# A two-layer cross-attention kernel: scores and positions as pairs of 64-row products, second-layer queries gathered, orders laid anew

## Chip, cores and metric

The kernel runs on the eight cores of one Trainium2 chip, each with 8 of the 64 batch entries; the cores exchange nothing. The metric is the device time of the slowest core in microseconds (us). A core has a matmul engine (PE, with its weight loads shown apart as PEld), a vector engine (DVE), a scalar engine (ACT), GpSimd (POOL) and a queue that issues DMAs (SP). Each runs its own list of instructions in order; they meet through semaphores.

## What is computed

Two layers follow each other, both with 16 heads of 64. x is (64, 128, 128), the context (64, 77, 128).

```
# layer 0, per batch entry
q, k, v = rope(rmsnorm(x) @ Wq), rope(rmsnorm(ctx) @ Wk), rmsnorm(ctx) @ Wv      # 4 key heads for 16
x = x + softmax(q k^T / 8 + mask) v @ Wo
x = x + (silu(n @ Wgate) * (n @ Wup)) @ Wdown,   n = rmsnorm(x)
# layer 1
q, k, v, r = x @ Wq, ctx @ Wk, ctx @ Wv, position_encoding @ Wr
ac = (q + content_bias) k^T
bd = rel_shift((q + position_bias) r^T)
ef = where(segment, (q + segment_bias) s1, (q + segment_bias) s0)
y = layernorm(softmax((ac + bd + ef) / 8 - mask) v @ Wo + x)
out = layernorm(relu(y @ W1 + b1) @ W2 + b2 + y)
```

## The kernel before, in words

One core takes its 8 entries (f, b or m in the code) through both layers. Every engine's list is written out by hand, call by call: a call such as `scores0(f, k)` waits on semaphores, issues some instructions and raises another. The same order holds in every execution. k = 0, 1 is a half of the heads; P, T, PT, AT exist once, so an entry's softmax goes through the same tiles as the one before it.

Heads stand in pairs on the partitions: chunk c holds head 2c on partitions 0 to 63 and head 2c + 1 on 64 to 127 (u = 0, 1; `half(u)`). Before the change a product contracts over all 128 partitions, with a key table that has the other head's half at zero: KT0 (layer 0, `evict_k`, L1037), KT1 (layer 1, `evict_keys`, L1087) and RB (the relative positions, `relative_positions`, on ACT at L1096, on DVE at L1634) hold each value block twice over, once per u, multiplied by `head_of`, which is one on that half and zero on the other. One product of 2 x 77 (or 2 x 108) columns then gives the scores of two heads. `position_biases` (L321) already works on 64-row halves, `weigh_values0` and `weigh_values1` on 64-column halves.

Layer 0, per entry: `project`, `transpose_q`, `transpose_k`, `scores0` (L369, two calls of four products into PSUM banks 0, 1 and 6, 7), on DVE `mask` and `row_max`, on ACT `exps`, on DVE `sums` and `weigh`, `transpose_probs` on PE with `evict_probs` on ACT, `weigh_values0`, `project_out`, and the MLP (`gate`, `up0`, `down0`). Entries overlap: while one is in its softmax, PE works on the MLP of an earlier one and on the projections of the next.

Layer 1 takes its queries from `project_q1`; `evict_q1` (DVE, L1650) writes them to QT1, whose last axis is the entry within a group of four, so the queries of one entry lie four elements apart. `positions` (L437) multiplies 32 query rows of all four entries of a group (128 stationary columns, contiguous in QT1) by a window of 108 relative positions; ACT and DVE evict each half of the result to ev, which has two buffers; SP writes them to HBM (`store_positions`, four DMAs of 216 KB a tile, L234) and reads them back skewed as BD (L242). The eviction of tile 2 waits until tile 0 is stored, since both use the first buffer. Positions 0 to 7 (first group) run on PE between the last calls of layer 0, positions 8 to 15 among the entries 1 and 2 of layer 1. POOL makes T from the segments, DVE adds BD (`add_positions`), then `scores1` (L459) with QT1 as weights and KT1 as moving operand, `add_scores`, and the softmax as above. `scores1(f + 1, 1)` must wait until the banks 6 and 7 are free of entry f's weighted values (`at_out`). `scaled_down` (DVE, L1603) scales wd once.

The chip times below are of this program; the loops around the changed products read

```python
for i in range(4):
    mm = nc.tensor.matmul(ps[:, S_BANKS[2 * k + i // 2], (i % 2) * 2 * C:(i % 2 + 1) * 2 * C],
                          QT1[f // GB][:, 4 * k + i, :, f % GB],
                          KT1[:, 4 * k + i, f % KB, :, :].rearrange("p u c -> p (u c)"), start=True, stop=True)
```

## Time and profile before

| what | value |
|---|---|
| median of 3 runs | 330.59 us (330.29 to 347.06) |
| the profiled execution | 329.97 us |
| span of its slowest core (core 4) | 328.2 us |
| spans of the eight cores | 323.3 to 328.2 us |
| instructions of PE | 2048 matmuls and 2048 weight loads |
| DMA | 26.20 MB, 80 GB/s in the mean |

The profile is of the slowest core. A busy share is the time in which an engine has an instruction under way; matmuls overlap each other, so the distance from one start to the next is the better measure of their cost. The chain of waits follows the work that ended last back to the start, from each instruction to what released it. Stages, from the order of the calls: start and the first entries of layer 0 to about 66 us, the rest of layer 0 to about 150, the first group of positions to 165, the last MLPs of layer 0 and the first scores of layer 1 to 205, the second group of positions to 230, entries 3 to 7 of layer 1 to 305, and the end.

### The profile page before, as it was taken

To read this page: it belongs to the slowest core of one execution; us is meant where nothing else is said; L and a number is where in the kernel's file an instruction comes from. 1 tells how busy PE (TensorE), PEld (TensorE's weight loads), DVE (VectorE), ACT (ScalarE), POOL (GpSimd) and SP (SyncE) were. 2 spreads that over 40 slices of the span, in tenths; PEclk is the share of its full clock that TensorE was granted. 3 is DMA by queue.
4 is the path that set the end of the run, shared out by engine and by line. 5 is a ranking of instruction groups with operands and counts; after the bars stand their busy time and mean duration, and the time that the engine had idled before them with its cause. 6 is when DMAs were issued, how large, how long until landed. Compare 5 with 4: busy or idle time off the path is not lost.

```text
span 328.2 us, 5770 instructions; the slowest of 8 cores (323.3 to 328.2 us)
## 1 busy us (share of the span) xinstructions
PE 291.2 (89%) x2048; PEld 251.2 (77%) x2048; DVE 230.8 (70%) x440; ACT 212.3 (65%) x594; POOL 117.7 (36%) x115
## 2 busy tenths in 40 slices
PE   0578998799989898989999999999989999998973
PEld 0367495676969685878988998989978888977872
DVE  1667739478878889676775788484668597676854
ACT  3469679697857776576463166636867678675851
POOL 0546305534341703663006350510347045244121
PEclk9959589799999999999999999999999999999999
DMA  6997100100003700000556303044440303000000
GB/s 143 276 307 202 27 0 0 32 3 24 14 0 106 224 16 8 2 1 10 217 218 212 108 0 108 1 162 165 143 178 0 108 8 118 0 10 0 10 8 25
DMA packets 14932, 26.20 MB, mean 80 GB/s; under 512 B 5507, under 2 KB 10680, under 8 KB 14776
## 3 DMA queue, kind: packets, MB, share of 16 engines
q1 hardware_dynamic: 14904, 25.84, 24.4%
q8 instruction: 16, 0.26, 0.3%
q14 instruction: 12, 0.10, 0.1%
HBM read 16.54 MB, written 9.29 MB: 79 GB/s over the span
## 4 chain that ended last, share of the span: by engine, by line
PE 59%; DVE 18%; ACT 13%; issue 6%; DMA 2%; POOL 1%; SPq 1%; POOLq 0%; DVEq 0%; ACTq 0%
PE ps L463 8%; ACT P L1071 7%; PE ps L443 6%; PE ps L380 5%; PE ps L395 5%; PE ps L387 4%; PE ps L479 4%; PE ps L373 4%; PE ps L433 4%; DVE MX L1515 3%; DVE RS L1520 2%; PE ps L318 2%; PE ps L365 2%; DVE P L1527 2%; PE ps L423 2%
## 5 line engine op out<-in xcount | busy, mean ns | idle before, releaser
L1071 ACT ACTIVATE P<-P,MX 128x77 f32<-128x77 f32 x256 | 68.7, 351 | 9.4 <-DVE MX L1515 9.3
L1027 ACT COPY PT<-ps 77x512 f32<-77x512 f32 x64 | 35.3, 585 | 22.1 <-PE ps L380 21.9
L380 PE MATMUL ps<-ident,P 128*77 128x128 f32 x256 | 36.6, 279 | 5.9 <-DVE P L1527 5.8
L380 PEld LDWEIGHTS ps<-ident,P 128*77 128x77 f32 x256 | 29.8, 150 | 12.3 <-DVE P L1527 10.3
L1520 DVE TENSOR_REDUCE RS<-P 128x8 f32<-128x616 f32 x32 | 25.3, 790 | 17.4 <-ACT P L1071 17.1
L395 PEld LDWEIGHTS ps<-wo,AT 128*128 128x128 f32 x256 | 31.6, 192 | 3.9 <-ACT HNT L1060 1.6
L395 PE MATMUL ps<-wo,AT 128*128 128x128 f32 x256 | 33.7, 277 | 0.8 <-ACT HNT L1060 0.8
L2130 POOL TENSOR_TENSOR T<-segf,DS 128x1232 f32<-128x1232 f32 x8 | 18.6, 2330 | 41.9 <-DVE DS L1678 26.3
L2076 POOL TENSOR_TENSOR T<-QE,rope_q 128x1024 f32<-128x1024 f32 x7 | 18.0, 2565 | 40.7 <-ACT QE L1078 40.7
L1527 DVE TENSOR_TENSOR P<-P,RS 128x616 f32<-128x616 f32 x32 | 27.9, 871 | 0.8
L1515 DVE TENSOR_REDUCE MX<-P 128x8 f32<-128x616 f32 x32 | 25.4, 794 | 0.9
L1031 ACT COPY AT<-ps 128x512 f32<-128x512 f32 x32 | 18.6, 587 | 9.9 <-PE ps L479 5.1
L2140 POOL TENSOR_TENSOR rs<-ve,halfneg 128x1 f32<-128x1 f32 x16 | 10.0, 622 | 37.3 <-DVE ve L1703 34.2
L1509 DVE TENSOR_TENSOR P<-ps,MK 128x616 f32<-128x616 f32 x16 | 12.7, 797 | 14.1 <-PE ps L373 13.7
L2136 POOL TENSOR_TENSOR BD<-BD,WM 128x1232 f32<-128x1232 f32 x8 | 20.7, 2589 | 1.4 <-DMA BD<-bd_scratch 1.2
L373 PE MATMUL ps<-KT,QT 128*128 128x154 f32 x128 | 20.5, 306 | 0.6 <-ACT KT L1042 0.6
L387 PE MATMUL ps<-PT,VA 77*64 77x512 f32 x64 | 18.7, 673 | 1.7 <-ACT PT L1027 1.6
L1671 DVE TENSOR_TENSOR P<-ps,T 128x616 f32<-128x616 f32 x16 | 12.7, 797 | 10.2 <-PE ps L463 10.1
L373 PEld LDWEIGHTS ps<-KT,QT 128*128 128x128 f32 x128 | 18.4, 197 | 1.9 <-ACT KT L1042 1.4
L1048 ACT COPY QT<-ps 128x512 f32<-128x512 f32 x16 | 9.4, 588 | 13.7 <-PE ps L365 13.7
L1127 ACT COPY ev<-ps 128x432 f32<-128x432 f32 x16 | 8.2, 518 | 14.4 <-PE ps L443 14.3
L365 PEld LDWEIGHTS ps<-ident,T 128*128 128x128 f32 x64 | 8.7, 165 | 10.8 <-issue 6.9
(156 smaller groups left out, 699.6 us busy)
## 6 DMA issues: line engine op xcount, KB each, us to landing
bd_scratch<-ev SPq DMA_DIRECT2D x32, 216.0 KB, 2.5
BD<-bd_scratch SPq DMA_DIRECT2D x8, 848.5 KB, 4.5
w_scratch<-BD SPq DMA_DIRECT2D x1, 1648.0 KB, 5.9
wo<-in_wo_dram SPq DMA_DIRECT2D x2, 512.0 KB, 7.7
WM<-w_scratch SPq DMA_DIRECT2D x1, 616.0 KB, 5.0
P<-in_wq_dram SPq DMA_DIRECT2D x2, 256.0 KB, 4.6
XT<-in_xT_dram SPq DMA_DIRECT2D x8, 64.0 KB
XC<-in_x_dram SPq DMA_DIRECT2D x8, 64.0 KB
```

The lines of the kernel that those rows point to most:

```text
L373: mm = nc.tensor.matmul(ps[:, S_BANKS[2 * k + i // 2], (i % 2) * 2 * C:(i % 2 + 1) * 2 * C], QT0[:, 4 * k + i, :], KT0[:, k, :, :].rearran ...
L380: mm = nc.tensor.transpose(ps[0:C, S_BANKS[n], (slot % 4) * S:(slot % 4 + 1) * S], P[:, slot, :], ident[:, :])
L387: mm = nc.tensor.matmul(ps[half(u), k, :], VA0[m % 2][:, 2 * k + u, :], PT[:, 8 * k + u:8 * k + 8:2, :], start=True, stop=True)
L395: mm = nc.tensor.matmul(ps[:, 5 if s is a else 4, 0:H], AT[:, c, :], (wo0 if s is a else t["wo1"])[:, c, :], start=(c == 0), stop=(c == CC ...
L443: mm = nc.tensor.matmul(ps[:, banks[i // 2], (i % 2) * 2 * CW:(i % 2 + 1) * 2 * CW], QT1[group][:, 4 * k + i, GS * tile:GS * (tile + 1), : ...
L463: mm = nc.tensor.matmul(ps[:, S_BANKS[2 * k + i // 2], (i % 2) * 2 * C:(i % 2 + 1) * 2 * C], QT1[f // GB][:, 4 * k + i, :, f % GB], KT1[:, ...
L1027: nc.scalar.copy(PT[:, 4 * n:4 * n + 4, :], ps[0:C, S_BANKS[n], :].rearrange("c (n q) -> c n q", n=4)).then_inc(s["pt_out"], 1)
L1071: last = nc.scalar.activation(P[:, n, :], P[:, n, :], ACT.Exp, bias=MX[:, n:n + 1])
L1515: nc.vector.tensor_reduce(MX[:, 8 * k:8 * k + 8], P[:, 8 * k:8 * k + 8, :], AX.X, ALU.max, negate=True).then_inc(s["s_max"], 1)
L1520: nc.vector.tensor_reduce(RS[:, h], P[:, h, :], AX.X, ALU.add).then_inc(s["sum_ready"], 1)
L1527: nc.vector.tensor_tensor(P[:, h, :], P[:, h, :], bcast_last(RS[:, h], C), ALU.mult).then_inc(s["p_normed"], 1)
L2136: nc.gpsimd.tensor_tensor(BD[f % 2][:, :, 0:C], BD[f % 2][:, :, 0:C], WM[:, :, :], ALU.add).then_inc(e["bd_masked"], 1)
```

## The change

Scores and positions are computed as pairs of 64-row products: for each chunk, u = 0 and u = 1 have a product of 77 (or 108) columns of their own, on partitions 0 to 63 and 64 to 127, into two different PSUM banks. KT0, KT1 and RB lose their second block, so their evictions write once instead of twice; `head_of` and `se0_of` are gone. Heads now come in the order (k, u, i), which the uses of PT, DW and WT follow. A new call on ACT, `gather_queries`, copies the queries of one entry from QT1 to a contiguous tile QC (two buffers), and `scores1` waits for it (`qc_out`) in place of `q_out`. All calls on PE, ACT, DVE and POOL stand in new orders; SP's list is unchanged. The diff, cut to its core and to the stretches of the orders that matter below:

```diff
-        KT1 = sb("KT1", [128, CC, KB, 2, C])
+        KT1 = sb("KT1", [128, CC, KB, C])
...
-        RB, PB = sb("RB", [128, CC, 2, J]), part(QT1b, CC * H + NH * D, [CC, JW])
+        RB, PB = sb("RB", [128, CC, J]), part(QT1b, CC * H + NH * D, [CC, JW])
...
+        QC = two("QC", [128, CC, S])
...
-                    mm = nc.tensor.matmul(ps[:, S_BANKS[2 * k + i // 2], (i % 2) * 2 * C:(i % 2 + 1) * 2 * C], QT0[:, 4 * k + i, :],
-                                          KT0[:, k, :, :].rearrange("p u c -> p (u c)"), start=True, stop=True)
+                    for u in range(2):
+                        mm = nc.tensor.matmul(ps[:, S_BANKS[2 * k + u], i * C:(i + 1) * C], QT0[half(u), 4 * k + i, :],
+                                              KT0[half(u), k, :], start=True, stop=True)
                 mm.then_inc(a["s_ready"], 1)
...
-                    mm = nc.tensor.matmul(ps[:, banks[i // 2], (i % 2) * 2 * CW:(i % 2 + 1) * 2 * CW],
-                                          QT1[group][:, 4 * k + i, GS * tile:GS * (tile + 1), :].rearrange("p s b -> p (s b)"),
-                                          RB[:, 4 * k + i, :, window(tile)], start=True, stop=True)
+                    for u in range(2):
+                        mm = nc.tensor.matmul(ps[:, banks[u], i * CW:(i + 1) * CW],
+                                              QT1[group][half(u), 4 * k + i, GS * tile:GS * (tile + 1), :].rearrange("p s b -> p (s b)"),
+                                              RB[half(u), 4 * k + i, window(tile)], start=True, stop=True)
...
-                pe.wait_ge(e["q_out"], 2 * f + k + 1)
+                pe.wait_ge(e["qc_out"], 2 * f + k + 1)
                 pe.wait_ge(g["key_out"], KEY_PIECES * (f // 2) + 2 * k + 2)
                 for i in range(4):
-                    mm = nc.tensor.matmul(ps[:, S_BANKS[2 * k + i // 2], (i % 2) * 2 * C:(i % 2 + 1) * 2 * C],
-                                          QT1[f // GB][:, 4 * k + i, :, f % GB],
-                                          KT1[:, 4 * k + i, f % KB, :, :].rearrange("p u c -> p (u c)"), start=True, stop=True)
+                    for u in range(2):
+                        mm = nc.tensor.matmul(ps[:, S_BANKS[2 * k + u], i * C:(i + 1) * C], QC[f % 2][half(u), 4 * k + i, :],
+                                              KT1[half(u), 4 * k + i, f % KB, :], start=True, stop=True)
                 mm.then_inc(e["s_ready"], 1)
 
...
-                                              PT[:, 2 * (4 * k + i) + u, :], start=True, stop=True)
+                                              PT[:, 8 * k + 4 * u + i, :], start=True, stop=True)
...
             pe.wait_ge(e["q_out"], 8)
             positions(0, (4, 5))
             pe.wait_ge(a["kt_out"], 8)
             positions(1, (3, 2))
             pe.wait_ge(a["at_out"], 14)
             scores0(7, 0)
+            transpose_q(7, 1)
             pe.wait_ge(e["bd_out_dve"], 1)
             pe.wait_ge(e["bd_out_act"], 1)
             positions(2, (4, 5))
+            pe.wait_ge(e["bd_out_dve"], 2)
             pe.wait_ge(e["bd_out_act"], 2)
-            pe.wait_ge(e["bd_out_dve"], 2)
             positions(3, (3, 2))
-            scores0(7, 1)
             pe.wait_ge(e["bd_out_act"], 3)
             pe.wait_ge(e["bd_out_dve"], 3)
             positions(4, (4, 5))
-            pe.wait_ge(e["bd_out_act"], 4)
+            scores0(7, 1)
             pe.wait_ge(e["bd_out_dve"], 4)
             positions(5, (3, 2))
             pe.wait_ge(e["bd_out_dve"], 5)
@@ -735,47 +726,46 @@
             pe.wait_ge(e["bd_out_act"], 6)
             positions(7, (3, 2))
...
             positions(12, (4, 3))
-            transpose_probs(1, 3, e)
             pe.wait_ge(e["pt_out"], 7)
             weigh_values1(1, 0)
+            rows_out(2)
             pe.wait_ge(e["bd_out_act"], 13)
             pe.wait_ge(e["bd_out_dve"], 13)
             positions(13, (4, 3))
             weigh_values1(1, 1)
-            transpose_normed1(0)
             pe.wait_ge(e["bd_out_act"], 14)
             pe.wait_ge(e["bd_out_dve"], 14)
             positions(14, (4, 3))
             pe.wait_ge(e["at_out"], 4)
             scores1(2, 1)
-            rows_out(2)
+            transpose_probs(2, 0, e)
             pe.wait_ge(e["bd_out_act"], 15)
             pe.wait_ge(e["bd_out_dve"], 15)
             positions(15, (4, 3))
-            transpose_probs(2, 0, e)
...
                 act.wait_ge(a["kt_ready"], f + 1)
-                if f == 0:
-                    act.wait_ge(g["head_ready"], 2)
-                for u in range(2):
-                    last = nc.scalar.activation(KT0[:, :, u, :], ps[:, 2, 0:2 * C].rearrange("p (k c) -> p k c", k=2), ACT.Copy,
-                                                scale=head_of[:, u:u + 1])
-                last.then_inc(a["kt_out"], 1)
+                nc.scalar.copy(KT0[:, :, :], ps[:, 2, 0:2 * C].rearrange("p (k c) -> p k c", k=2)).then_inc(a["kt_out"], 1)
...
-                for u in range(2):
-                    last = nc.scalar.activation(KT1[:, 2 * j:2 * j + 2, slots, u, :],
-                                                ps[:, bank, 0:4 * C].rearrange("p (k b c) -> p k b c", k=2, b=2), ACT.Copy,
-                                                scale=head_of[:, u:u + 1])
-                last.then_inc(g["key_out"], 1)
+                nc.scalar.copy(KT1[:, 2 * j:2 * j + 2, slots, :],
+                               ps[:, bank, 0:4 * C].rearrange("p (k b c) -> p k b c", k=2, b=2)).then_inc(g["key_out"], 1)
...
-                    for u in range(2):
-                        last = nc.scalar.activation(RB[:, c, u, :], ps[:, 3 + c2 % 3, k * J:(k + 1) * J], ACT.Identity,
-                                                    scale=head_of[:, u:u + 1], bias=se0_of[:, u, c:c + 1])
+                    last = nc.scalar.activation(RB[:, c, :], ps[:, 3 + c2 % 3, k * J:(k + 1) * J], ACT.Identity, bias=se0[:, c:c + 1])
...
+            def gather_queries(f, k):
+
+                act.wait_ge(e["q_out"], 2 * f + k + 1)
+                nc.scalar.copy(QC[f % 2][:, 4 * k:4 * k + 4, :], QT1[f // GB][:, 4 * k:4 * k + 4, :, f % GB]).then_inc(e["qc_out"], 1)
...
-            evict_q(0, 0)
             evict_q(0, 1)
             split_high(1)
             evict_kv(0)
             evict_qt(0, 0)
+            evict_k(0)
+            act.wait_ge(g["rb_out"], 1)
             position_products(0)
+            relative_positions(1)
+            position_products(1)
             evict_qt(0, 1)
-            evict_k(0)
-            context_high(1)
-            position_products(1)
-            split_high(2)
-            relative_positions(1)
             evict_kv(1)
             exps(0, 0, a)
...
@@ -1423,63 +1420,68 @@
             exps(4, 0, e)
             exps(4, 1, e)
             evict_normed1(2)
+            gather_queries(5, 1)
             evict_values(4, 1)
             exps(4, 2, e)
+            relu(2)
             exps(4, 3, e)
-            relu(2)
             evict_probs(4, 0, e)
+            gather_queries(6, 0)
+            evict_keys(3, 0, 5)
             evict_probs(4, 1, e)
-            evict_keys(3, 0, 5)
+            gather_queries(6, 1)
+            evict_keys(3, 1, 3)
+            evict_keys(3, 2, 5)
...
-                    for u in range(2):
-                        last = nc.vector.tensor_scalar(RB[:, c, u, :], ps[:, 3 + c2 % 3, k * J:(k + 1) * J],
-                                                       se0[:, c:c + 1], head_of[:, u:u + 1], ALU.add, ALU.mult)
+                    last = nc.vector.tensor_scalar(RB[:, c, :], ps[:, 3 + c2 % 3, k * J:(k + 1) * J], se0[:, c:c + 1], None, ALU.add)
...
             sums(0, 0, a)
             weigh(0, 0, a)
+            mean_squares(2)
             sums(0, 1, a)
+            scaled_down()
             weigh(0, 1, a)
             rope_sin(1)
-            mean_squares(2)
             rope(1)
```

## Rows read from the trace of the kernel before

**Rows 1.** The page: busy us of each engine; its chain of waits by engine.
```profile
PE 291.2 (89%) x2048; PEld 251.2 (77%) x2048; DVE 230.8 (70%) x440; ACT 212.3 (65%) x594; POOL 117.7 (36%) x115
...
PE 59%; DVE 18%; ACT 13%; issue 6%; DMA 2%; POOL 1%; SPq 1%; POOLq 0%; DVEq 0%; ACTq 0%
```

**Rows 2.** Chain of waits by line: 66:151, 151:165, 165:205, 205:230, 230:305 us.
```profile
by line: PE ps L387 8.4%; PE ps L373 8.3%; ACT P L1071 8.2%; PE ps L433 6.6%; PE ps L380 5.1%; PE ps L423 4.6%; PE ps L395 4.2%; issue 4.1%; DVE MX L1515 3.8%; DVE P L1509 3.6%; PE ps L365 3.4%; DVE T L1546 2.9%; DVE P L1527 2.9%; DVE RS L1
by line: PE ps L443 62.7%; PE ps L373 14.9%; ACT P L1071 6.8%; DVE RS L1520 5.8%; PE ps L365 5.5%; ACT ev L1127 3.7%; issue 0.7%
by line: PE ps L433 18.4%; PE ps L395 10.5%; PE ps L380 9.5%; PE ps L463 9.4%; PE ps L414 6.7%; PE ps L423 6.7%; PE ps L408 6.7%; ACT P L1071 5.3%; PE ps L387 5.0%; PE ps L479 4.7%; PE ps L85 2.7%; DVE P L1527 2.0%; DVE RS L1520 2.0%; DVE M
by line: PE ps L443 36.6%; PE ps L463 15.6%; PE ps L479 8.2%; PE ps L395 6.3%; issue 6.1%; DVE T L1665 5.7%; ACT P L1071 4.0%; PE ps L380 3.5%; DVE RS L1520 3.2%; DVE ev L1659 3.0%; DVE P L1527 2.8%; ACT PT L1027 2.4%; PE ps L485 1.0%; PE p
by line: PE ps L463 24.6%; PE ps L479 10.5%; PE ps L380 8.3%; PE ps L395 7.5%; ACT P L1071 7.0%; PE ps L498 4.8%; issue 3.8%; PE ps L492 3.7%; DVE MX L1515 3.2%; PE ps L318 3.1%; DVE P L1527 2.9%; PE ps L85 2.2%; DVE P L1671 2.2%; DVE RS L1
```

**Rows 3.** Table by stretch, 230:305: PE, PEld, DVE, ACT, POOL busy (instructions), PEclk, DMA.
```profile
230.00:305.00 75.00, 71.26 (x561) 64.53 (x561) 54.16 (x117) 53.11 (x154) 30.08 (x24) 1.00 0.18 62
```

**Rows 4.** Timeline of PE, merged: start, us, engine, line, operation, tiles, shapes, count.
```profile
154.51 1.21 PE L373 MATMUL ps<-KT,QT 128*128 128x154 f32 x8
155.56 3.08 PE L443 MATMUL ps<-RB,QT1a 128*128 128x216 f32 x16
187.11 2.03 PE L463 MATMUL ps<-KT,QT1a 128*128 128x154 f32 x8
```

**Rows 5.** Groups by line, weight loads: busy us, mean ns, idle before.
```profile
L373 PEld LDWEIGHTS ps<-KT,QT 128*128 128x128 f32 x128 | 18.4, 197 | 1.9 <-ACT KT L1042 1.4 <-issue 0.2
L463 PEld LDWEIGHTS ps<-KT,QT1a 128*128 128x128 f32 x64 | 15.6, 327 | 0.2 <-ACT AT L1031 0.2
```

**Rows 6.** Timeline around one position_biases call (L329), from narrow windows.
```profile
81.62 0.29 PE L373 MATMUL ps<-KT,QT 128*128 128x154 f32 x1
81.84 0.19 PEld L329 LDWEIGHTS ps<-QT1b,ones 64*128 64x128 f32 x2 [0.16 <-issue]
81.84 0.30 PEld L329 LDWEIGHTS ps<-QT1b,ones 64*128 64x128 f32 x4 [0.16 <-issue]
82.30 0.52 PE L329 MATMUL ps<-QT1b,ones 64*128 64x206 f32 x4
82.74 0.19 PEld L373 LDWEIGHTS ps<-KT,QT 128*128 128x128 f32 x1 [0.25 <-issue]
```

**Rows 7.** Timeline of the first positions' eviction and store; last, its DMAs' landing.
```profile
154.72 0.61 DVE L1659 COPY ev<-ps 128x432 f32<-128x432 f32 x1 [0.85 <-PE ps L443]
155.79 9.90 SPq L234 DMA_DIRECT2D bd_scratch<-ev  x12
161.19 0.52 ACT L1127 COPY ev<-ps 128x432 f32<-128x432 f32 x1 [1.77 <-PE ps L443]
165.27 0.80 DVE L1527 TENSOR_TENSOR P<-P,RS 128x616 f32<-128x616 f32 x1
...
DMA to landing us min/median/max: 2.2/2.5/4.0
```

**Rows 8.** Pieces of the chain of waits at the start: start, us, what, count.
```profile
17.77 1.67 DVE RB L1642 x4
21.27 0.58 ACT KT L1042 x2
30.88 0.81 ACT KT L1091 x2
32.33 1.65 ACT RB L1104 x4
50.92 2.58 DVE wd L1605
```

**Rows 9.** Groups by line: two passes near the new copy, busy us and mean ns.
```profile
L1023 ACT ACTIVATE wq_high<-QT1b 128x1024 fp32r<-128x1024 f32 x1 | 1.1, 1055 | 0.0
L1652 DVE TENSOR_TENSOR QT1b<-ps,cbs 128x512 f32<-128x512 f32 x8 | 8.6, 1093 | 2.5 <-PE ps L433 2.5
```

More of the change, by code:

```diff
@@ L386, in weigh_values0 @@
                 for u in range(2):
[L387 removed]
+                    mm = nc.tensor.matmul(ps[half(u), k, :], VA0[m % 2][:, 2 * k + u, :], PT[:, 8 * k + 4 * u:8 * k + 4 * u + 4, :],
                                           start=True, stop=True)
@@ L821, in _ @@
             positions(11, (4, 3))
-            values(2, 0)
+            pe.wait_ge(e["pt_out"], 6)
+            scores1(2, 0)
+            transpose_normed1(0)
             transpose_probs(1, 2, e)
+            transpose_probs(1, 3, e)
             pe.wait_ge(e["bd_out_dve"], 12)
@@ L858, in _ @@
             transpose_probs(2, 2, e)
-            down1(0)
-            project_out(1, 1, e)
+            pe.wait_ge(e["pt_out"], 10)
+            scores1(3, 0)
             transpose_probs(2, 3, e)
@@ L1208, in _ @@
             evict_probs(1, 2, a)
+            evict_keys(1, 0, 4)
+            split_high(3)
             evict_probs(1, 3, a)
+            context_high(1)
             evict_attn(1, 0, a)
             evict_qt(2, 0)
-            evict_keys(1, 0, 4)
+            evict_keys(1, 1, 5)
+            evict_k(2)
+            evict_attn(1, 1, a)
+            normed(0)
             evict_qt(2, 1)
-            evict_attn(1, 1, a)
-            evict_k(2)
-            evict_keys(1, 1, 5)
-            normed(0)
+            evict_keys(1, 2, 4)
             split_high(4)
-            evict_keys(1, 2, 4)
             evict_keys(1, 3, 5)
+            evict_normed(0)
             exps(2, 0, a)
             exps(2, 1, a)
-            evict_normed(0)
             evict_q(3, 0)
@@ L1351, in _ @@
             evict_x1(6)
+            gather_queries(1, 0)
             normed(7)
@@ L1395, in _ @@
+            evict_values(2, 1)
+            relu(0)
             evict_probs(2, 1, e)
-            exps(2, 2, e)
-            evict_values(2, 1)
-            exps(2, 3, e)
-            relu(0)
             evict_keys(2, 0, 5)
-            evict_keys(2, 1, 3)
             evict_probs(2, 2, e)
             evict_probs(2, 3, e)
+            gather_queries(3, 1)
+            gather_queries(4, 0)
             evict_attn(2, 0, e)
+            evict_keys(2, 1, 3)
             evict_keys(2, 2, 5)
+            exps(3, 0, e)
@@ L1406, in _ @@
             evict_attn(2, 1, e)
-            exps(3, 0, e)
+            evict_values(3, 0)
+            gather_queries(4, 1)
+            gather_queries(5, 0)
             evict_normed1(1)
+            evict_values(3, 1)
             evict_keys(2, 3, 3)
             exps(3, 1, e)
-            evict_values(3, 0)
+            exps(3, 2, e)
+            exps(3, 3, e)
             relu(1)
-            exps(3, 2, e)
-            evict_values(3, 1)
-            exps(3, 3, e)
             evict_probs(3, 0, e)
@@ L1495, in constants @@
                 nc.vector.memset(ones[:, :], 1.0).then_inc(a["consts"], 1)
-                nc.vector.memset(head_of[:, :], 0.0).then_inc(g["head_ready"], 1)
-                dve.wait_ge(g["head_ready"], 1)
-                for u in range(2):
-                    last = nc.vector.memset(head_of[half(u), u:u + 1], 1.0)
-                last.then_inc(g["head_ready"], 1)
             def mask(f, k):
@@ L1621, in small_terms @@
                 nc.vector.tensor_scalar(cbs[:, :], cb, SCALE, None, ALU.mult)
-                dve.wait_ge(g["head_ready"], 2)
-                for u in range(2):
-                    nc.vector.tensor_scalar(se0_of[:, u, :], se0, head_of[:, u:u + 1], None, ALU.mult)
                 nc.vector.tensor_tensor(dpb[:, :], pb, cb, ALU.subtract)
@@ L1822, in _ @@
             weigh(5, 0, a)
-            mean_squares(7)
-            sums(5, 1, a)
-            gate_times(3)
-            weigh(5, 1, a)
-            rope_sin(6)
-            residual0(4)
-            rope(6)
-            up_times(3)
+            sums(5, 1, a)
+            rope_sin(6)
+            weigh(5, 1, a)
+            rope(6)
+            gate_times(3)
+            residual0(4)
+            up_times(3)
+            mean_squares(7)
             mean_mlp(4)
```

689 lines of the change are left out of this document (339 added, 350 removed).

## The prediction

> **What bounds the kernel.** I read the busy shares first [rows 1]. PE is busy 291 of 328 us and has 59% of the chain of waits; DVE (18%) and ACT (13%) come far behind. But that chain is a mean, so I read it by stretch [rows 2]. Adding the PE entries that each line lists gives PE's part at least: 41% in the first layer (66 to 151 us), 83% while the first positions are made (151 to 165), 80% from there to 205, 71% from 205 to 230, 65% from 230 to 305. L463, the second layer's scores, alone is 24.6% of the last stretch, 18.5 us, which is all ten of its calls there at 1.9 us each. So that stretch has its scores on the path in full. From 230 to 305 ACT is busy 53 and DVE 54 of 75 us, so both have room, and the granted clock is 1.00, the 2.4 GHz level [rows 3]. PE's time per product is therefore the thing to work out.
>
> **What one call costs now.** A float32 product shows as two matmuls and two weight loads; a call has four products, eight matmuls. Eight matmuls of L373 (first-layer scores, 154 columns) take 1.21 us with the last one's own 0.29: (1.21 - 0.29)/7 = 0.131 apart. L443 (positions, 216 columns): (3.08 - 0.35)/15 = 0.182. L463 (154 columns, as L373): (2.03 - 0.40)/7 = 0.233 [rows 4]. The last is slow through its weights: its load takes 327 ns, where L373's takes 197 [rows 5], because the queries of one batch lie four elements apart in QT1. So a call costs 8 x 0.131 = 1.05 us (scores0), 8 x 0.182 = 1.46 (positions), 8 x 0.233 = 1.87 (scores1).
>
> **What one call costs after.** Each 154-column product becomes two 64-row products of 77 columns, u = 0 and 1. The trace has such pairs: L329, the position biases, 64 rows by 206 columns. Two of its loads together take 0.19 us, as one does, and four take 0.30: the halves load side by side and the next pair starts 0.30 - 0.19 = 0.11 later. Its last two pairs of matmuls take 0.52, so they start about 0.18 apart, the price of one 206-column matmul: the halves also stream side by side [rows 6]. A pair of 77 columns needs only half of 0.131 = 0.065 to stream (108 columns: 0.091), so the loads set the pace: 8 x 0.11 = 0.88 per call.
>
> To this comes a change of mode on both sides. The last L373 matmul before L329 starts at 81.62 and would free its place at 81.75; the first L329 load starts at 81.84, 0.09 later. On the way back the last pair starts at 82.48, is through at 82.65, and the next load starts at 82.74: 0.09 again [rows 6]. The load behind the gap is not hidden either (0.11). A call alone between full products takes 0.09 + 0.88 + 0.065 + 0.09 + 0.11 = 1.24 us (positions 1.26); a block of n calls about 0.88n + 0.36.
>
> The Trainium skill has a rule that speaks against this (TensorE: Matmul & The Clock Gate, Part 3, "The mechanism"): a weight load overlaps a running matmul only where it goes to another row group. Taken so, a pair could not load under its own halves' products, a slot would be 0.11 + 0.065 instead of 0.11, and a call alone 1.69. L329's pairs, 0.18 apart and not 0.28, disagree; what it would give is rival three.
>
> **The sum, by stretch** (from the new order on PE):
> - 0 to 66 us: six scores0 calls stand alone, 1.24 - 1.05 = +0.19 each: +1.1, charged in full.
> - 66 to 151: four alone, +0.8; scores0(4) is one block of two, 2.12 against 2.10; scores0(3) surrounds position_biases(3), so three groups share one mode and about 0.35 is saved. +0.4, by 41%: +0.2.
> - 151 to 165: eight positions calls and two scores0 were 8 x 1.46 + 2 x 1.05 = 13.8 us; as two blocks (3 and 7 calls) 10 x 0.88 + 0.72 = 9.5. The 4.3 don't all arrive: tile 2 is evicted into ev's first buffer, which must have been stored. Tile 0 was evicted by 155.3; the first store was issued at 155.79, four issues take 2.4 us (twelve lasted 9.9 with their gaps), and a store lands 2.5 us after issue, so the buffer was free at about 160.7, just ahead of the eviction at 161.19 that needed it [rows 7]. Ended 1.1 us earlier, tile 0 frees the buffer at 159.6. ACT's exps(7, 1) stand behind that eviction (done 160.8) and need 1.1, DVE's sums and weigh 1.8 more: 163.7, where weigh(7, 0) ended at about 166.1. I take -2.5 instead of 4.3 x 83% = 3.6.
> - 165 to 205: three scores1 calls alone, 3 x (1.24 - 1.87) = -1.9; by 80%: -1.5.
> - 205 to 230: one scores1 alone (-0.6), six positions alone (6 x -0.20 = -1.2), two pairs positions plus scores1 (2.14 against 3.33, -1.2 each): -4.2; by 71%: -3.0.
> - 230 to 305: ten scores1 alone, -6.3; by 65%: -4.1.
> PE in all: -9.8.
>
> Tables without zero blocks. Of pairs of instructions one is left, with the same output size each: relative_positions on DVE 1.67 to 0.83, on ACT 1.65 to 0.83, evict_k 0.58 to 0.29, evict_keys 0.81 to 0.40. One of each stands on the chain at the start [rows 8]: -0.8 - 0.8 - 0.3 - 0.4 = -2.3. The further 7 evict_k and 15 evict_keys are ACT time off the path; I count only those in layer 1 against the gather. The small head_of work is under 0.3 us.
>
> scaled_down. It took 2.58 us on the chain at 50.92 for 128x512 elements [rows 8]; it now stands ahead of weigh(0, 1), near 33 us, where the chain runs through ACT. Either nothing comes of it (it delays that weigh as much) or all: -2.6 to 0, middle -1.3.
>
> gather_queries, new: 16 copies of 128x512 on ACT, read four elements apart. Bounds: half of ACT's copy of 1024 elements, 0.53 us; or DVE's pass over 128x512 with the same stride, 1.09 [rows 9]. The nearer is the same engine: 0.6, 9.6 us in all; evict_keys in layer 1 gives back 8 x 0.4 = 3.2. ACT has about 6.5% of the chain from 165 on (5.3, 6.4 and 7.0% in the lines of [rows 2]): +0.4; at 1.09 +0.9. The new wait is scores1 on qc_out instead of q_out: behind it stand all later products on PE. It costs nothing as long as the gathers run before the previous batch's exps end, which the order on ACT gives them; one that is late puts its 0.6 us on the path.
>
> Orders. SP's program and POOL's work are unchanged; loads still follow x_split and squared, and POOL only gets its turns in another order. On ACT position_products(0) now waits for rb_out, with evict_qt(0, 1) queued behind it, but context_high(1) and split_high(2) have left their places ahead of the first exps. I set the rest of the new orders at nothing, with 4 us to either side.
>
> Sum: -9.8 - 2.3 - 1.3 + 0.4 = -13.0. The profiled execution took 329.97 us (span 328.2 and 1.8 around it); the median of the runs is 330.59, 0.6 above. 330.0 - 13.0 = **317 us**.
>
> **Rivals.**
> 1. The relief is half eaten by latency (0.20). A batch of layer 1 also hands P, PT and the banks from engine to engine; with PE shorter, DVE and ACT, at 54 and 53 of then 69 us, are waited for more. For it: 29% to 35% of the chain from 205 on is not listed as PE. Half of 1.5 + 3.0 + 4.1 lost, and nothing from scaled_down: 317 + 4.3 + 1.3 = 322.6.
> 2. The new orders put work late (0.08): one microsecond for each of the five batches between 66 and 151 on top of rival 1 would give 327.6. The chain there is 41% PE, so who stands behind whom matters; nothing in the rows says it happens.
> 3. Loads not hidden under the own half's products (0.03). A call alone is 0.09 + 8 x 0.175 + 0.2 = 1.69: scores0 +0.64, scores1 -0.18, positions (0.20 a slot) +0.43. By stretch +3.8, +2.1, +2.0, -0.4, +1.4, -1.2 = +7.7, less 3.2 for the rest: 334.5.
> 4. Slower: the two halves' loads go one after the other once products are shorter than loads (0.05). A call is 16 x 0.11 + 0.36 = 2.12: scores0 +1.07, positions +0.66, scores1 +0.25. By stretch +6.4, +3.5, +3.7, +0.6, +3.8, +1.6 = +19.6, less 3.2: 346. It decides from about 1.5 us a call on. Against it: loads 0.19 us for two.
> 5. More than forecast (0.02): every PE saving counts in full and the orders help: 308.
>
> **Chances.** The forecast, 311 to 322, has 0.62. The range 309 to 326 takes in rival 1, full PE savings (3.8 more), the ends of scaled_down and the gather, and most of the 4 us of order; it leaves out rivals 2 to 5, 0.18. Within 2% of 330.6 is 324.0 to 337.2, about what a measurement tells from no change. Faster: 0.62 + 0.02 + two thirds of rival 1 = 0.77; same: 0.07 + 0.08 + 0.03 = 0.18; slower 0.05.
>
> **What would show it.** Two scores matmuls starting together, 0.11 us between pairs, 0.09 us gaps at their ends, loads under 0.2 us where L463 had 0.33; the calls at about 1.0 us; the eviction of tile 2 waiting for a store; the first exps 1 to 2 us earlier; gathers of about 0.6 us; the distance between batches of layer 1 near 13.8 us (five in 75 us are 15 now). Wrong would make it: pairs that don't start together, exps or sums late behind a gather, or PE gaps grown by what the products lost.

## The result and the profile after

The changed kernel takes **304.27 us** (median; 302.71 to 305.34), 0.9208 of the time before, 95% interval 0.9157 to 0.9259. That is 26 us less, where 13 were forecast: 317, with a range down to 309. Some executions are disturbed and take some per cent longer; the ratios here leave them out and the medians don't, so for m1_dve and m4_back below go by the ratio.

The page of the changed kernel (slowest core, span 302.7 us): busy times, granted clock in 40 slices, chain of waits.

```profile
PE 270.4 (89%) x2432; PEld 225.6 (75%) x2432; DVE 225.5 (74%) x431; ACT 215.8 (71%) x582; POOL 116.9 (39%) x115
...
PEclk9955999999999999999999999999999999999999
...
PE 55%; ACT 20%; DVE 14%; issue 6%; POOL 2%; DMA 1%; SPq 1%; POOLq 0%; DVEq 0%; ACTq 0%
```

Against [rows 1], PE is busy 21 us less in a span that is 25.5 us shorter. Its share is 89% as before. That fits a PE whose savings come off the span in full, but doesn't show it; the experiments do. The granted clock is the second thing to see. This is the same line of the kernel before:

```profile
PEclk9959589799999999999999999999999999999999
```

Before, the clock drops again in the fifth, sixth and eighth slice (33 to 66 us); after, it is full from the fifth slice on. The slowest core sets the time, and before, it ran at 0.50 from 34 to 43 us, longer at a stretch than any other core there: its span of 328.2 stands 4 us above the median of the eight cores. From before to after that median falls by 23.5 us.

One scores call of the changed kernel, from narrow windows (PE, then the weight loads):

```profile
125.62 1.12 PE L373 MATMUL ps<-KT,QT 64*128 64x77 f32 x16
126.67 0.66 PE L364 MATMUL ps<-ident,T 128*128 128x128 f32 x4
...
125.62 0.97 PEld L373 LDWEIGHTS ps<-KT,QT 64*128 64x128 f32 x16
126.67 0.31 PEld L364 LDWEIGHTS ps<-ident,T 128*128 128x128 f32 x3
```

From its first load to the next call's it takes 1.05 us. Groups by line (columns as in [rows 5]):

```profile
L465 PEld LDWEIGHTS ps<-KT,QC 64*128 64x128 f32 x256 | 15.5, 187 | 3.6 <-ACT PT L1016 1.5 <-issue 1.0 <-ACT AT L1020 0.7
L1121 ACT COPY QC<-QT1b 128x512 f32<-128x512 f32 x8 | 9.2, 1163 | 0.0
L1121 ACT COPY QC<-QT1a 128x512 f32<-128x512 f32 x8 | 9.1, 1134 | 0.0
L1075 ACT COPY KT<-ps 128x308 f32<-128x308 f32 x16 | 6.6, 436 | 0.0
L1602 DVE TENSOR_SCALAR wd<-wd 128x512 f32<-128x512 f32 x1 | 0.4, 374 | 0.0
```

The scores' loads take 187 ns where [rows 5] had 327. A gather takes 1.13 to 1.16 us, twice the forecast. scaled_down takes 0.37 us, where [rows 8] had 2.58.

**An account of PE.** I gave each matmul its distance to the next start at the full clock as its slot, 0.1 us or so to a change of mode (between products of 128 rows and of 64), and called the rest waiting (slowest core). Slots 264.7 before and 240.7 after; mode changes 6.0 and 12.5; waits, a slower clock among them, 43.1 and 36.4. PE's work fell by 24.0 - 6.5 = 17.5 us and its waits by 6.7, together 24.2 of the 25.5.

### The profile page after: what moved, and what is told of

Its sections match the earlier page's. It is cut to its first block, busy times and chain, and to the rows that moved or that the text cites. A ratio compares the mean times of both kernels' runs of the same rounds, so it can differ in the third digit from the quotient of the medians.

```text
span 302.7 us, 6499 instructions; the slowest of 8 cores (299.9 to 302.7 us)
## 1 busy us (share of the span) xinstructions
PE 270.4 (89%) x2432; PEld 225.6 (75%) x2432; DVE 225.5 (74%) x431; ACT 215.8 (71%) x582; POOL 116.9 (39%) x115
## 4 chain that ended last, share of the span: by engine, by line
PE 55%; ACT 20%; DVE 14%; issue 6%; POOL 2%; DMA 1%; SPq 1%; POOLq 0%; DVEq 0%; ACTq 0%
ACT P L1056 9%; PE ps L380 6%; PE ps L395 5%; PE ps L465 4%; PE ps L373 4%; PE ps L433 4%; PE ps L387 4%; PE ps L480 4%; PE ps L444 3%; PE ps L364 3%; ACT QC L1121 3%; ACT QE L1063 3%; PE ps L85 2%; DVE RS L1517 2%; PE ps L423 2%
## 5 line engine op out<-in xcount | busy, mean ns | idle before, releaser
L1016 ACT COPY PT<-ps 77x512 f32<-77x512 f32 x64 | 35.8, 589 | 15.7 <-PE ps L380 15.6
L380 PEld LDWEIGHTS ps<-ident,P 128*77 128x77 f32 x256 | 29.1, 148 | 11.8 <-DVE P L1524 8.6
L2120 POOL TENSOR_TENSOR T<-segf,DS 128x1232 f32<-128x1232 f32 x8 | 19.9, 2487 | 26.6 <-DVE DS L1669 25.2
L1524 DVE TENSOR_TENSOR P<-P,RS 128x616 f32<-128x616 f32 x32 | 26.2, 818 | 0.8
L2130 POOL TENSOR_TENSOR rs<-ve,halfneg 128x1 f32<-128x1 f32 x16 | 9.0, 562 | 38.0 <-DVE ve L1694 35.6
L1506 DVE TENSOR_TENSOR P<-ps,MK 128x616 f32<-128x616 f32 x16 | 12.8, 799 | 10.3 <-PE ps L373 9.9
L373 PE MATMUL ps<-KT,QT 64*128 64x77 f32 x256 | 19.3, 296 | 0.2 <-ACT QT L1033 0.2
L373 PEld LDWEIGHTS ps<-KT,QT 64*128 64x128 f32 x256 | 17.1, 204 | 3.0 <-issue 1.9
L465 PE MATMUL ps<-KT,QC 64*128 64x77 f32 x256 | 17.8, 279 | 1.3 <-ACT PT L1016 1.0
L465 PEld LDWEIGHTS ps<-KT,QC 64*128 64x128 f32 x256 | 15.5, 187 | 3.6 <-ACT PT L1016 1.5
L2077 POOL TENSOR_TENSOR KA<-KS,rope_k 77x256 f32<-77x256 f32 x8 | 8.3, 1038 | 25.1 <-ACT VA L1069 25.1
L387 PE MATMUL ps<-PT,VA 77*64 77x512 f32 x64 | 17.1, 615 | 0.1
```

The costliest lines, as they stand in the source:

```text
L373: mm = nc.tensor.matmul(ps[:, S_BANKS[2 * k + u], i * C:(i + 1) * C], QT0[half(u), 4 * k + i, :], KT0[half(u), k, :], start=True, stop=True)
L380: mm = nc.tensor.transpose(ps[0:C, S_BANKS[n], (slot % 4) * S:(slot % 4 + 1) * S], P[:, slot, :], ident[:, :])
L387: mm = nc.tensor.matmul(ps[half(u), k, :], VA0[m % 2][:, 2 * k + u, :], PT[:, 8 * k + 4 * u:8 * k + 4 * u + 4, :], start=True, stop=True)
L465: mm = nc.tensor.matmul(ps[:, S_BANKS[2 * k + u], i * C:(i + 1) * C], QC[f % 2][half(u), 4 * k + i, :], KT1[half(u), 4 * k + i, f % KB, :] ...
L1016: nc.scalar.copy(PT[:, 4 * n:4 * n + 4, :], ps[0:C, S_BANKS[n], :].rearrange("c (n q) -> c n q", n=4)).then_inc(s["pt_out"], 1)
L1524: nc.vector.tensor_tensor(P[:, h, :], P[:, h, :], bcast_last(RS[:, h], C), ALU.mult).then_inc(s["p_normed"], 1)
```

## The experiments

Their order: which part brings the time, what PE's work is worth, where the old orders lose, what the other terms cost. "Span" is the median of the eight cores' spans in the profiled execution; "low clock" is (1 - granted clock) summed over each us from 20 to 296 us, the mean of the cores. Where the start is the same, spans differ by up to 1 us by chance. Each ratio is to executions of the kernel before that ran beside the kernel's own, so where ratio and us disagree, go by the ratio.

| kernel | us | ratio [95%] | span | low clock |
|---|---|---|---|---|
| before | 330.44 | 1 | 324.0 | 4.8 |
| changed | 304.27 | 0.9208 [0.9157, 0.9259] | 300.5 | 0.6 |
| e1_orders | 326.03 | 0.9911 [0.9878, 0.9944] | 323.4 | 1.3 |
| e2_products | 320.29 | 0.9730 [0.9704, 0.9755] | 316.9 | 7.2 |
| e3_no_gather | 320.41 | 0.9739 [0.9690, 0.9787] | 316.6 | 4.5 |
| e4_scores1_twice | 317.64 | 0.9644 [0.9611, 0.9678] | 313.7 | 0.6 |
| e5_scores0_twice | 315.12 | 0.9593 [0.9538, 0.9648] | 312.7 | 0.0 |
| e6_halves_in_turn | 319.93 | 0.9739 [0.9691, 0.9787] | 317.5 | 0.0 |
| h1_new_then_old | 315.78 | 0.9605 [0.9577, 0.9634] | 312.5 | 4.9 |
| h2_old_then_new | 309.16 | 0.9401 [0.9374, 0.9429] | 306.0 | 4.1 |
| g_after | 302.14 | 0.9190 [0.9153, 0.9227] | 298.8 | 0.1 |
| g_e2 | 315.16 | 0.9593 [0.9559, 0.9627] | 312.2 | 7.1 |
| m1_dve | 317.04 | 0.9518 [0.9471, 0.9565] | 310.3 | 3.6 |
| m2_act | 314.85 | 0.9549 [0.9510, 0.9588] | 310.8 | 3.9 |
| m3_both | 314.71 | 0.9548 [0.9511, 0.9586] | 310.4 | 3.8 |
| m4_back | 317.93 | 0.9453 [0.9403, 0.9503] | 308.1 | 3.9 |
| f1_filled | 308.58 | 0.9396 [0.9350, 0.9441] | 305.9 | 0.5 |
| t_tables_twice | 311.38 | 0.9473 [0.9432, 0.9514] | 306.6 | 3.0 |
| s_scaled_late | 304.70 | 0.9267 [0.9225, 0.9309] | 301.5 | 1.7 |
| f2_before_filled | 329.51 | 0.9997 [0.9959, 1.0035] | 322.9 | 3.2 |

### Orders alone, products alone

e1 keeps the products and tables of before (no QC, no gathers) and takes the new orders. e2 takes products, tables and gathers, and keeps the orders of before, each gather put in beside the ACT calls that surround it in the changed kernel.

```diff
 # e1                                        # e2
-scores, positions: pairs of 64 rows         -all lists in their new orders
+scores, positions: 2 x 77 columns, zeros    +all lists as before, gathers put in
```

> The kernel before with the new orders on all engines, but with its own products, tables with zero blocks and strided queries; no gather. Theory A (PE's time counts in full; the trace of after shows its slots 24.0 us fewer, mode changes 6.5 us more, and PE waits 6.7 us fewer, nearly all between 24 and 66 us): the orders alone bring those waits only, 330.4 - 6 = 324 us. Theory B (PE's saving counts by its share of the chain, -9.8 as predicted, and the orders brought the other 13 us): 317 us.

> The products, tables and the gather of the kernel after in the orders of before; each gather stands on ACT behind the same call as in the kernel after. Theory A: 304.3 + 6 = 310 us. Theory B: 317 to 320 us. If products and orders only work together, e1 and this one together save clearly less than 26 us.

Orders alone bring 3 us, products alone 9, both 26. Each theory missed one of the two runs: A wanted 310 for e2, B wanted 317 for e1. What holds is the last sentence, that the two save clearly less by themselves. Fourteen of the 26 exist only where both are together, so neither part has a price of its own.

### What PE's work is worth under the new orders

```diff
 # e3: scores1 without the gather
-            gather_queries(...)                          # all 16
-   QC[f % 2][half(u), 4 * k + i, :]
+   QT1[f // GB][half(u), 4 * k + i, :, f % GB]
 # e4 (scores1), e5 (scores0)
-                for i in range(4):
+                for i in [0, 1, 2, 3] * 2:
 # e6, in scores0, positions, scores1
-                for i in range(4):
-                    for u in range(2):
+                for u in range(2):
+                    for i in range(4):
```

> The kernel after without the gather: scores1 reads its queries four elements apart from QT1, as before, in pairs of 64 rows. Each pair slot is then set by the strided load, about 0.23 us for 0.11, +0.98 us a call, 15.7 us in 16 calls; ACT loses 16 copies. Theory A (in full): 304.3 + 15 = 319 us. Theory B (by the listed PE share of the chain, 0.65 to 0.8): +11, 315 us. A third: if ACT's copies cost as much as the loads they replace, no change, 304 to 306.

> The kernel after with each call of scores1 doing its eight products twice over into the same places: +8 slots of 0.11 us, 0.88 us a call, 14.1 us on PE in 16 calls, nothing else changed. Theory A: nearly all of it shows, 304.3 + 13 = 317 us. Theory B (by the chain's PE share, about 0.65 to 0.7): +9.5, 314 us. If PE has been relieved so far that others are the bound, +5 or less.

> The changed kernel with the products of scores0 (first layer) issued twice into the same places; nothing else changes. PE gets 0.88 us more in each of 16 calls, 14.1 us, all of it in layer 0. Theory (under the new orders PE's work counts nearly in full, in layer 0 as scores1 showed it for layer 1): 304.3 + 12 to 14 = 316 to 318. Rival (the share by which the prediction weighted PE before, 41% between 66 and 151 us, in full before that and 83% after, still holds in layer 0): 6 calls in full 5.3, 8 calls by 41% 2.9, 2 calls by 83% 1.5, in all +9.7: 314. Rival (layer 0 is bound by its handovers, not PE): less than +6, below 310.

> The changed kernel with the two loops around the changed products exchanged: u outside, i inside, in scores0, positions and scores1. The same 64-row products, but the four of one half are issued in a row, then the four of the other; nothing else changes. Theory (the gain of the pairs is that two products in neighbouring places of the list lie on different halves and load and stream side by side): a call takes 16 x 0.11 + 0.36 = 2.12 us in place of 1.24, so 48 calls add 0.88 each = 42 us of PE; with PE's slope near 1 the time is about 304 + 35 to 42 = 339 to 346, above the kernel before (330). Rival (the order of the products doesn't matter, the halves find each other anyway): 304, the same as the changed kernel. Between: if only the loads are serial and the next load hides under the product of the same half, 0.07 to 0.09 a product, 304 + 15 to 25.

Calls of scores1 last 2.02 us in e3 (1.05 with the gather; median distance to the next call): 16 x 0.97 = 15.6 us of PE for 16.1 of span. That ratio flatters PE a little: six cores of e3 also ran at 0.50 for some us near 270 to 283 us, which is 2.8 of its low clock. e4 adds 14.3 and the span 13.2. e5 adds 16 x 0.89 = 14.3, the span 12.2. Its time, 315.1, stands between the theory's 316 and the first rival's 314, so the stretch has to decide. Between entries 2 and 7 of layer 0 e5 loses 7.7 of the 8.9 us put in there: 86%, where the prediction had weighted this stretch at 41%. The rivals that let scores0 count by its share, or hardly at all, fall.

e3 shows one thing more, in its groups by line:

```profile
L465 PEld LDWEIGHTS ps<-KT,QT1a 64*128 64x128 f32 x128 | 15.6, 324 | 1.0 <-issue 0.5 <-ACT AT L1020 0.4
```

A load of strided queries takes as long with 64 rows as with 128, 0.32 us. Without the gather, pairs bring scores1 nothing (2.02 a call, 1.87 before).

In e6 a call is neither the 1.05 of the pairs nor the 2.12 expected (PE, then loads):

```profile
184.72 1.62 PE L465 MATMUL ps<-KT,QC 64*128 64x77 f32 x16
...
184.72 1.48 PEld L465 LDWEIGHTS ps<-KT,QC 64*128 64x128 f32 x16
```

1.55 us to the next call, by turns 0.11 and 0.06 apart. 32 x 0.50 + 16 x 0.53 = 24.5 us more PE, 17 more span. The order of the products matters, so pairs do run side by side; one half's own loads cost 0.085 a product in the mean, not 0.11. That size was wrong, and the time missed its range, 339 to 346; it lies in the range for a case in between, 319 to 329.

### Where the old orders lose

h1 runs the new orders up to the first entry of layer 1 and the old ones from there; h2 the reverse. g_after and g_e2 keep all lists and let the gathers copy contiguous data of the same size, so their scores are of other data.

```diff
 # g_after, g_e2
-   nc.scalar.copy(QC[...], QT1[f // GB][:, 4 * k:4 * k + 4, :, f % GB])
+   nc.scalar.copy(QC[...], ctxT[...])          # 512 contiguous elements
```

> The products of the kernel after; all lists in the new orders up to the first entry of layer 1 (PE to project_q1(7, 1), ACT to evict_values(0, 1), DVE to evict_q1(7, 0), POOL to masked_positions(2)), in the orders of before from there on. In the runs so far the new products in old orders reach the first add_scores 4 us and the end 16 us later than the kernel after. Theory C (the old lists lose where the products got shortest, in layer 1): 304 + 12 = 316 us. Rival D (a bad start is carried to the end): 304 to 307 us.

> The reverse: products of the kernel after, old orders up to the first entry of layer 1, new ones from there. Theory C: 304 + 4.5 = 308.5 us; with the run before it, the two losses add up to the 16 us of the old orders. Rival D: 316 to 320 us.

> The kernel after, where the 16 copies of gather_queries read 512 consecutive elements of the context in place of the entry's strided queries (so the second layer's scores are of other queries): the copy should fall from 1.15 to about 0.6 us, ACT has 9 us less, 6 to 7 of them in layer 1. Theory A (PE sets the time under the new orders, ACT has room): 303 to 304.5 us. Rival E (the copies stand on the path, as ACT's 20% of the chain says): 297 to 300 us.

> The same in the old orders (new products, old orders, copies without the stride; the second layer's scores are of other queries). Rival E (in the old orders it is the copies, put among exps and evictions, that make DVE and PE wait): 320.3 falls by 6 to 9, to 311 to 314 us. Theory C (the lists as a whole are laid for longer products): 317 to 320 us.

Of the 16.4 us of span between e2 and the changed kernel, the old layer 1 costs 12.0 (h1) and the old layer 0 5.5 (h2), as theory C had it. The gather without its stride, in g_after's groups by line:

```profile
L1121 ACT COPY QC<-ctxT 128x512 f32<-128x512 f32 x16 | 9.8, 626 | 0.0
```

It took 0.63 us; that gives e2 back 4.5 us by the ratio (4.7 of span), between what the two views expected, and the changed kernel nothing that its time resolves (span -1.7). With the shorter copies old and new orders stand 13.4 us of span apart instead of 16.4, so the old lists feel the gather's length more.

Where h1 goes over to the old lists, 4.6 us go within one entry. Its waits from 193 to 206 us, DVE's and then PE's (line, waited for, total, times, longest):

```profile
DVE RS L1518 <- ACT P L1057: 5.3, 1, 5.3
...
PE ps L444 <- DVE ev L1651: 2.5, 1, 2.5
PE ps L444 <- ACT ev L1116: 1.4, 2, 1.2
```

exps(1, 3) stand on ACT behind two evictions of probabilities and two gathers; DVE's sums wait for them; evict_positions(10) is queued behind the sums; PE waits 2.5 us for that. Four kernels move these calls:

```diff
 # m1 (DVE, from h1)            # m2 (ACT, from h1)             # m4 (ACT, from the changed kernel)
+evict_positions(10, 3)          exps(1, 2, e)                  -exps(1, 3, e)
 sums(1, 1, e)                  +evict_positions_late(9, 3)      evict_positions(10, 4)
-evict_positions(10, 3)         +evict_positions(9, 5)           evict_probs(1, 0, e)
                                +exps(1, 3, e)                   gather_queries(2, 1)
 # m3: m1 and m2                 evict_probs(1, 0, e)            evict_probs(1, 1, e)
                                 gather_queries(2, 1)            gather_queries(3, 0)
                                 ...                            +exps(1, 3, e)
```

> The kernel that goes over to the orders of before at the first entry of layer 1 (315.8), with one call moved on DVE: evict_positions(10) stands one place earlier, ahead of sums(1, 1). Theory (a call queued behind a wait of 5.3 us holds PE up): the tile's products end at 199.1 and its eviction starts then instead of at 201.8, so PE's wait of 2.46 us ahead of the next positions goes: 315.8 - 2.4 = 313.4. Rival (the late exps themselves are what holds the entry up, and PE only waits at another place): 315.8.

> The same kernel (315.8) with the calls of ACT between exps(1, 2) and exps(1, 3) in the changed kernel's order: exps(1, 3) stand behind the two evictions of positions 9 and ahead of evict_probs(1, 0), gather(2, 1), evict_probs(1, 1) and gather(3, 0); DVE's list stays. Theory (the late exps hold up DVE's sums and all that is queued behind them): sums(1, 1) start some 3 us earlier, evict_positions(10) is no longer late, and the entry gets back 3 to 4.6 us: 311 to 313. Rival (the evictions of probabilities and the gathers are then late by the 1.1 us of the exps, which hold up PE's transposes and scores1): -1 to +1, 315 to 317.

> Both moves. Theory: the loss of this place, 4.6 us, goes in full and the later ones (2 to 4 entries on, 7 us) stay: 311.2. If the two moves free the same wait, as m2 alone; if what is won is waited for again at the end, 315.

> The changed kernel (304.3) with one call moved on ACT: exps(1, 3) stand where the order of before has them, behind evict_positions(10), evict_probs(1, 0), gather(2, 1), evict_probs(1, 1) and gather(3, 0). Theory (late exps hold up DVE's sums and what is queued there): the exps end about 3.5 us later (0.5 + 2 x 0.6 + 2 x 1.15 = 4.0 less the gaps), and PE, which has no room under these orders, gets 2 to 4 us later: 306 to 308. Rival (the handovers have that much room): 304.3.

m1 to m3 give back 1.7 to 2.2 us of span each, the two moves together no more than one; m2 had been expected to give 3 to 4.6, m3 4.6. In m1 PE's wait of 2.5 us shrinks to 1.4 or less, yet seven of eight cores still fall to 0.50 near 200 us. With exps(1, 3) early PE waits 2.2 us at another call, scores1 behind ACT's eviction of probabilities (m3's waits of PE, same stretch):

```profile
PE ps L465 <- ACT PT L1017: 2.2, 1, 2.2
```

So at this place the old lists have late calls one behind the other, and mending one uncovers the next. The reverse is plain: in the changed kernel the one call moved back costs 7.6 us, twice what was expected, and none of it comes back by the end. Waits of m4, 193 to 212 us, then its table by stretch (columns as in [rows 3]):

```profile
DVE RS L1517 <- ACT P L1056: 5.2, 1, 5.2
...
PE ps L444 <- DVE ev L1650: 5.1, 1, 5.1
```

```profile
198.00:203.90 5.90, 0.84 (x5) 0.27 (x3) 1.78 (x5) 4.05 (x9) 0.00 (x0) 0.87 0.28 113
203.90:208.90 5.00, 5.00 (x39) 4.86 (x40) 3.93 (x6) 0.79 (x2) 4.00 (x2) 0.50 0.22 87
208.90:214.00 5.10, 5.10 (x71) 4.27 (x71) 2.08 (x4) 4.54 (x13) 0.13 (x1) 0.98 0.24 93
```

PE's wait grew by 4.7 us, the span by 7.6. Behind the wait the granted clock is 0.50, the 1.2 GHz level, on all eight cores. f1 tells the two apart: it is m4 with PE kept at work through the wait.

```diff
 # f1, in values, ahead of the wait
-                product_of_parts(nc, ps[0:C, 5, :], ...)
+                for _ in range(7 if (f, k) == (2, 0) else 1):
+                    mm = product_of_parts(nc, ps[0:C, 5, :], ...)
```

> The kernel with exps(1, 3) moved back (m4: 311 to 312, span 308.1 against 300.5 of the changed kernel), with the products of values(2, 0), which stand ahead of PE's wait of 5.06 us, issued seven times over into the same place instead of once, 6 x 0.7 = 4.2 us more; nothing else changes. The wait for the eviction remains, but PE works through most of it. Theory (behind the wait PE runs at its lower clock, 0.50 for some 6 to 7 us, and that costs up to 3.4 us beside the wait's own 4.7): 3 us come back, span 305, time 308 to 309, with no stretch at 0.50. Rival (the wait alone costs; the lower clock is hidden): as m4, 311 to 312.

The same stretches of f1:

```profile
198.00:203.90 5.90, 5.23 (x25) 3.20 (x24) 1.45 (x4) 4.38 (x9) 0.00 (x0) 1.00 0.32 131
203.90:208.90 5.00, 4.66 (x67) 4.32 (x69) 4.97 (x8) 2.25 (x5) 3.67 (x2) 1.00 0.15 60
```

The clock stays at 1.00, PE gets 67 matmuls done where m4 had 39, and 2.2 us of span come back (2.7 from the first mask on, as f1 began 0.5 later). Of m4's 7.6 us the lower clock thus cost some 2.7 and the wait the rest. e2, g_e2, e3, h1 and m1 to m4 all show such stretches in layer 1 (e2 loses 4.4 of its 7.2 there); the changed kernel has none between 30 and 296 us on any core. That a wait turns into a lower clock is shown at this one place; for the others there are only the rows of the clock.

### The other terms

t_tables_twice evicts KT0, KT1 and RB twice, once of the two into a spare place. s_scaled_late puts scaled_down back behind weigh(1, 0). f2 is the kernel before, with products that nobody needs ahead of a wait of PE near 52 us.

```diff
 # t, at each of the four evictions
+   for u in range(2):
+       last = nc.scalar.copy(KT0b[:, :, u, :], ...)
 # f2, in project_keys
-                for k in range(2):
+                for k in [0, 1] * (4 if (pair, j) == (1, 0) else 1):
```

> The changed kernel with the evictions of the tables KT0, KT1 and RB each done twice, the second time into a spare place (as many passes as the kernel before made); nothing else changes. Theory of the prediction (one of each stands on the chain at the start): 304.3 + 0.8 + 0.8 + 0.3 + 0.4 = 306.6, and ACT's further 22 evictions (7 x 0.29, 15 x 0.44 = 8.6 us) add nothing. Rival (they are hidden): 304.3, within 0.2%. Rival (ACT's time counts too under the new orders): up to 304.3 + 11 = 315.

> The changed kernel with scaled_down on DVE back in its old place in DVE's list, behind weigh(1, 0); nothing else changes. Theory of the prediction: it stands on the chain there for what it takes, 0 to +2.6 us: 304.3 to 306.9. It took 2.58 us in that place before and 0.37 in its new place. Rival: it costs more than its own length, because PE falls to its lower clock in the gap (the kernel before had a stretch at 0.5 near 55 to 61 us, the changed one none there): +3 to +6, 307 to 310, with that stretch back in the granted clock.

> The kernel before with the products of project_keys(1, 0), which stand ahead of a wait of 1.9 to 2.2 us near 52 us, issued four times over into the same place instead of once, about 1.8 us more of PE's work; nothing else changes. Theory (the stretch at 0.50 from 54 to 61 us comes from that wait and the short ones ahead of it, and costs up to 1.7 to 3.4 us): it goes, and the kernel gets 1 to 3 us faster, 326 to 328, though PE does more. Rival (the clock had fallen before that wait, or the slow stretch is hidden behind DVE and ACT): no change, 329 to 330.

Tables twice cost 6.1 us of span, 2.8 of them by the second entry's mask, 4.5 by the fourth's, nothing more in layer 0 and 1.7 in layer 1. Low-clock stretches near 25 and 62 us came with it (low clock 3.0). So 311.4 lies between the theory's 306.6 and the second rival's 315: the 2.3 us of the prediction fit the start alone. How much of the rest is ACT's own time and how much the clock was not told apart.

scaled_down late costs nothing that can be told from chance (0.2 us from the first mask on), and the slow stretch near 55 us doesn't return. f2's theory missed by the time, which stayed (0.9997). The stretch near 55 to 61 us is gone from every core, and the span's median fell by 1.2 us; but the slowest core spent 31 to 43 us at 0.50, as the slowest core of the kernel before had done at 34 to 43, and it sets the time. So f2 prices that one stretch at about 1 us, hardly more than chance. What the low clock before 45 us costs, which f2 left as it was, is not shown.

No kernel of the series beat the changed one by more than its interval.

## Why the prediction was wrong, by its steps

**The step that failed: "I set the rest of the new orders at nothing, with 4 us to either side".** With the same products, old and new orders are 17 us apart (e2 against the changed kernel). 317 us described the new products under the old orders: e2 took 320.3, close to rival 1's 322.6. That nearness is partly luck, as e2 lost 4.5 us to the gather's stride (g_e2), where the sum had 0.4 for the whole gather. Rival 1's mechanism, PE waiting more for DVE and ACT, is seen under the old lists at the one place that was opened (h1), with the clock on top. Rival 5, 308 with a chance of 0.02, came nearest: PE savings count nearly in full and the orders help. The measured 304.3 lies below it still.

**The weights by the chain went wrong with it.** Unweighted, the prediction's PE terms are +1.1 + 0.4 - 4.3 - 1.9 - 4.2 - 6.3 = -15.2; the account says -17.5. The sizes were near. Weighting them down to -9.8 was wrong: the shares of [rows 2] say what PE held up in a given order of the lists, and the change replaced the order. Under the new one PE's work counts 0.85 to 0.92 (e5, e4), 1.03 in e3 with a lower clock in it, 0.7 in e6.

**Call costs** held. A pair slot of 0.11 us, gaps of 0.09, 0.187 us a load and 1.05 us a call show; the prediction's 1.24 counts the gap ahead and the unhidden load, 0.20, with it. Rivals 3 and 4 fall with that.

**The clock** has no term in the sum. I read it for 230 to 305 us alone [rows 3], where it is 1.00, and not for the start, nor asked what shorter products would do to it. It is a likely second reason why products under the old orders give so little: e2's low clock is 7.2 us against 4.8 before. f1 shows such a cost in m4 alone, not in e2.

**Tables** were put at -2.3; taken back they cost 6.1 of span (0.9473 against 0.9208 in time). Only instructions on the chain were counted. The entries behind the start were delayed too, by ACT's passes off the chain, by the lower clock that came with them, or by both.

**scaled_down**, 0 to -2.6, taken at -1.3: nothing came of it. Its 2.58 us were not its own length (below).

**gather_queries**, taken at 0.6 us, is 1.15: the upper bound of 1.09 was the nearer, since the stride and not the engine sets it (0.63 without). In the changed kernel the difference costs nothing that its time resolves. This is the chain of waits there from 213 to 283 us:

```profile
by line: ACT P L1056 13.0%; PE ps L465 12.3%; PE ps L480 11.4%; ACT QC L1121 10.3%; PE ps L395 8.1%; PE ps L380 6.5%; ACT PT L1016 5.2%; ACT HT L1132 4.6%; PE ps L493 4.5%; PE ps L317 3.5%; DVE P L1662 2.3%; ACT AT L1020 2.2%; ACT KT L1075 
```

The gather holds 10.3% of 70 us, 7.2, yet halving it took 1.7 off the span. Read in the other direction, that is the same mistake.

What stays open: which other calls of the old lists are late; and how the old layer 0's 5.5 us divide between waits and clock.

## What to carry to other kernels

A share of the chain of waits prices a saving only while the order of the lists stands; where a change relays the lists, put the saving in the bound engine in full as one end of the range and the old order's share as the other. After shortening the bound engine's work, look for each call that the next engine now waits for: one of them in the wrong place cost 7.6 us. Read the granted clock in every stretch: where it falls behind a wait, the wait costs more than its own length.

## What the runs showed of the hardware

**A wait of PE can cost twice.** In m4, behind 5.06 us without a product the granted clock was 0.50 for the next 5 us and more; with products in the wait (f1) it stayed at 1.00 and 2.7 us came back. The Trainium skill (TensorE: Matmul & The Clock Gate, Part 1, "HAM oscillation — how this bites in real kernels") tells of waits for DMAs that make each next burst of matmuls start at the lower clock. m4 and f1 agree, though the wait here is for another engine.

**A short DVE operation can last as long as POOL's.** The kernel before at 50 us, DVE and POOL:

```profile
50.92 2.58 DVE L1605 TENSOR_SCALAR wd<-wd 128x512 f32<-128x512 f32 x1
...
50.33 2.88 POOL L2076 TENSOR_TENSOR T<-QE,rope_q 128x1024 f32<-128x1024 f32 x1 [10.30 <-ACT QE L1078]
```

scaled_down began under POOL's operation and ended 0.29 us behind it, on every core within 0.01 us of the same 2.58. In the changed kernel it meets no POOL operation and takes 0.37; put late again (s_scaled_late), 0.42. The changed kernel has such stalls as well: a DVE operation on 128x2 elements, 0.17 us elsewhere, takes 2.10 under the same POOL operation. The kernel before had one like it at 123.7 us, 1.87 long.

```profile
30.18 2.10 DVE L1573 TENSOR_SCALAR ms<-ss 128x2 f32<-128x2 f32 x1
...
29.91 2.35 POOL L2066 TENSOR_TENSOR T<-QE,rope_q 128x1024 f32<-128x1024 f32 x1 [2.23 <-ACT QE L1063]
```

The Trainium skill (SBUF — State Buffer, "SBUF: two separate sides") describes the pair of ports that DVE and GpSimd share as a lock held for a whole instruction, the other engine blocking meanwhile; DVE takes it in a two-port mode, or with two inputs in SBUF against a GpSimd operation that reads there. These rows agree, though they show durations and not ports.

**A step of four float32 elements costs ACT and the weight loads alike.** ACT's copy of 512 elements a partition took 1.15 us with that step (changed kernel) and 0.63 without (g_after). A weight load took 0.32 to 0.33 us with it, with 64 rows (e3) as with 128 (before), and 0.19 without (the changed kernel's scores1).
